# Fetching the rows of eleven chunks by single transfers of SyncE and ScalarE instead of by gathers of POOL

### What does this kernel compute?

```python
for t in range(3):
    msg = relu(x[src] @ W_e[t].T + b_e[t])          # per edge
    msg = where((edge_type == t)[:, None], msg, 0)
    parts.append(segment_sum(msg, dst, num_segments=N))
agg = concatenate([relu(x)] + parts, axis=1)        # N x 512
for t in range(3):
    updated = where((node_type == t)[:, None], agg @ W_n[t].T + b_n[t], updated)
out = layernorm(x + updated + x)
```

### What does the change do?

In 11 of the 45 iterations (8, 15, ..., 43 and 11, 18, ..., 39) POOL leaves out the last of its 16 gathers. The 128 rows of that gather are fetched ahead of time by 128 transfers of one row (512 bytes), 19 in an iteration, from SyncE's queue for six chunks and from ScalarE's for five, into buffers of two slots. Each transfer's row number is loaded into a register. To have the row numbers in one partition, SyncE writes 11 columns of the index tile to DRAM and reads them back before the first iteration. ScalarE issues its transfers in parts of 6, 6 and 7, before the masks, before the root and after it.

```diff
+SIDE_EVERY, SIDE_QUOTA, SIDE_SLOTS = 7, 19, 2
+SYNC_AT = [8 + SIDE_EVERY * s for s in range(6)]
+SCALAR_AT = [11 + SIDE_EVERY * s for s in range(5)]
...
+        def fetch_side(engine, first, last, at, places, slots, got):
+            e = first
+            while e < last:
+                s = e // P
+                end = min(last, (s + 1) * P)
+                if e == s * P and s >= SIDE_SLOTS:
+                    engine.wait_ge(group_summed, NG * at[s - SIDE_SLOTS] + NG)
+                _, starts = nc.values_load_multi_w_load_instructions(
+                    places[0:1, e:end], engines=(engine.engine,), min_val=0,
+                    max_val=N * T - 1, skip_runtime_bounds_check_because="rows of the table")
+                for i, start in enumerate(starts):
+                    p = e - s * P + i
+                    engine.dma_start(slots[p:p + 1, s % SIDE_SLOTS, :], table[bass.ds(start, 1), :]
+                                     ).then_inc(got[s % SIDE_SLOTS], 16)
+                e = end
...
+            sp.wait_ge(setup_copied, KEY_UNIT)
+            rows, cols = side_columns(SYNC_AT, 0)
+            sp.dma_start(rows, cols, allow_slow_non_contiguous=True).then_inc(side_out, 16)
+            rows, cols = side_columns(SCALAR_AT, len(SYNC_AT))
+            sp.dma_start(rows, cols, allow_slow_non_contiguous=True).then_inc(side_out, 16)
+            sp.wait_ge(side_out, 32)
+            sp.dma_start(side_row[:, :], side_dram[0:len(SYNC_AT) * P].rearrange("(a c) -> a c", a=1)
+                         ).then_inc(side_in, 16)
+            sp.dma_start(first_i[0:1, 0:len(SCALAR_AT) * P],
+                         side_dram[len(SYNC_AT) * P:len(SIDE_AT) * P].rearrange("(a c) -> a c", a=1)
+                         ).then_inc(side_in, 16)
+            sp.wait_ge(side_in, 32)
             for j in range(1, NI):
...
                 iteration(j)
+                fetch_side(sp, (j - 1) * SIDE_QUOTA, min(j * SIDE_QUOTA, len(SYNC_AT) * P), SYNC_AT, side_row, sync_side, sync_got)
...
                     for slot in range(GC * g, GC * g + GC):
+                        if j in SIDE_AT and slot == CT - 1:
+                            continue
...
+                if j == 1:
+                    act.wait_ge(side_in, 32)
+                if j > 0:
+                    side_part(0)
                 if fin:
                     mask_selfs(j - 1)
                     finish_x(j - 1, first=isinstance(j, int) and j == 1)
+                if j > 0:
+                    side_part(1)
                 if j > 1:
                     finish_sd(j - 2)
...
+                if j > 0:
+                    side_part(2)
...
+                    rows = msg[:, GC * g + c, :]
+                    if side_of is not None and c == GC - 1:
+                        rows = side_rows(side_of)
```

More of the change, by code:

```diff
@@ L106 @@
 assert NB * XB == NT - 1 and NB == 12
+SIDE_EVERY, SIDE_QUOTA, SIDE_SLOTS = 7, 19, 2
+SYNC_AT = [8 + SIDE_EVERY * s for s in range(6)]
+SCALAR_AT = [11 + SIDE_EVERY * s for s in range(5)]
+SIDE_AT = SYNC_AT + SCALAR_AT
+assert SIDE_QUOTA * SIDE_EVERY >= P and max(SIDE_AT) < NI - 1
 AGG = (0, 1, 2)
@@ L119, in build @@
     table = nc.dram_tensor("message_table", [N * T, D], F32, kind="Internal").ap()
+    side_dram = nc.dram_tensor("side_rows", [len(SIDE_AT) * P], I32, kind="Internal").ap()
     stats_dram = nc.dram_tensor("stats_row", [ROWS + HR], F32, kind="Internal").ap()
@@ L191, in build @@
         msg = tab[:, :, :, :].rearrange("p a j c -> p (a j c)")[:, 0:CT * D].rearrange("p (c d) -> p c d", d=D)
+        side_row = sb("side_row", [1, len(SYNC_AT) * P], I32)
+        sync_side = sb("sync_side", [P, SIDE_SLOTS, D])
+        scalar_side = sb("scalar_side", [P, SIDE_SLOTS, D])
         we_raw = sb("we_raw", [P, T, D])
@@ L252, in build @@
         group_summed, added = sem("group_summed"), sem("added")
+        side_out, side_in = sem("side_out"), sem("side_in")
+        sync_got = [sem(f"sync_got{a}") for a in range(SIDE_SLOTS)]
+        scalar_got = [sem(f"scalar_got{a}") for a in range(SIDE_SLOTS)]
         self_got = [sem(f"self_got{a}") for a in range(2)]
@@ L310, in self_rows, with side_columns @@
             return xg[0:min(P, N - tile * P), first:first + T, :]
+        def side_columns(at, out_at):
+            first, n = 2 * at[0] + 1, len(at)
+            low = first - (2 * SIDE_EVERY - 1)
+            cols = idx_t[:, low:low + 2 * SIDE_EVERY * n, :].rearrange("p (s b) c -> p s b c", b=2 * SIDE_EVERY)
+            return (side_dram[out_at * P:(out_at + n) * P].rearrange("(s p) -> p s", p=P),
+                    cols[:, :, 2 * SIDE_EVERY - 1:2 * SIDE_EVERY, HC - 1:HC].rearrange("p s b c -> p (s b c)"))
+        def fetch_side(engine, first, last, at, places, slots, got):
[13 more added lines that the diff above has]
+                e = end
         def load_x(engine, b, par):
@@ L666, in iteration, with side_part @@
                     finish_x(extra, 1, first=extra == 0)
+                def side_part(part, parts=3):
+                    first = (j - 1) * SIDE_QUOTA
+                    fetch_side(act, min(first + part * SIDE_QUOTA // parts, len(SCALAR_AT) * P),
+                               min(first + (part + 1) * SIDE_QUOTA // parts, len(SCALAR_AT) * P),
+                               SCALAR_AT, first_i, scalar_side, scalar_got)
                 if early:
                     early_copy(j)
+                if j == 1:
+                    act.wait_ge(side_in, 32)
+                if j > 0:
+                    side_part(0)
                 if fin:
@@ L1220, in early_sum, with side_rows, sum_group @@
                 ins.then_inc(e_summed, 1)
-            def sum_group(nth, g, ending=False):
+            def side_rows(j):
+                at, slots, got = ((SYNC_AT, sync_side, sync_got) if j in SYNC_AT else
+                                  (SCALAR_AT, scalar_side, scalar_got))
+                s = at.index(j)
+                pe.wait_ge(got[s % SIDE_SLOTS], 16 * P * (s // SIDE_SLOTS + 1))
+                return slots[:, s % SIDE_SLOTS, :]
+            def sum_group(nth, g, ending=False, side_of=None):
                 for c in range(GC):
+                    rows = msg[:, GC * g + c, :]
+                    if side_of is not None and c == GC - 1:
+                        rows = side_rows(side_of)
                     if ending and c == GC - 1:
                         pe.wait_ge(last_gathered, 16)
-                    ins = pe.matmul(sums_bank(nth), msg[:, GC * g + c, :], hot[:, GC * g + c, :],
+                    ins = pe.matmul(sums_bank(nth), rows, hot[:, GC * g + c, :],
                                     start=(c == 0), stop=(c == GC - 1))
@@ L1286, in iteration @@
                     ending = last and g == NG - 1
-                    pe.wait_ge(gathered[g], GC * 16 * j + (GC - 1 if ending else GC) * 16)
-                    sum_group(nth, g, ending)
+                    by_pool = GC * (j + 1) - (sum(i <= j for i in SIDE_AT) if g == NG - 1 else 0)
+                    pe.wait_ge(gathered[g], (by_pool - ending) * 16)
+                    sum_group(nth, g, ending, j if j in SIDE_AT and g == NG - 1 else None)
                     if j > 1 and g == 0:
```

### What does the profiler show before the change?

How to read it: one execution, slowest core, us unless ns; L and a number is a source line. 1 busy time by engine, 2 the same in 40 slices (tenths; PEclk the granted TensorE clock), 3 DMA queues, 4 the chain that set the end, 5 groups by cost and what they waited for, 6 DMA issues and landing times.

```text
span 1157.7 us, 9120 instructions
## 1 busy us (share of the span) xinstructions
PE 716.5 (62%) x2671; PEld 488.1 (42%) x2671; DVE 503.4 (43%) x1187; ACT 132.3 (11%) x350; POOL 754.6 (65%) x808
## 2 busy tenths in 40 slices
PE   5572267667566756765676577656666754476636
PEld 3241145445344534443454444444444443254424
DVE  4498744453344335433543453345334422243414
ACT  2274001000000100010001000100010000011101
POOL 7676667666666666666666666666666666566662
PEclk9586666767766776777668667777776676688867
DMA  7475132122122121221221221212212222122221
GB/s 202 129 239 157 46 48 75 44 70 71 48 64 71 48 68 50 64 71 43 70 70 48 66 71 47 70 44 71 70 46 77 70 81 71 41 67 68 55 54 28
DMA packets 52797, 83.75 MB, mean 72 GB/s; under 512 B 15203, under 2 KB 34832, under 8 KB 52750
## 3 DMA queue, kind: packets, MB, share of 16 engines
q0 software_dynamic: 25312, 51.89, 18.1%
q1 hardware_dynamic: 24878, 27.41, 7.4%
q10 hardware_dynamic: 2560, 3.88, 1.3%
HBM read 70.32 MB, written 12.80 MB: 72 GB/s over the span
## 4 chain that ended last, share of the span: by engine, by line
another core or an unknown queue 42%; DVE 26%; PE 15%; issue 12%; POOL 2%; DVEq 1%; DMA 1%; ACT 1%; SPq 0%; ACTq 0%
PE ps L1226 6%; DVE acc L934 4%; DVE h L1003 4%; DVE work L926 3%; PE ps L1258 3%; PE ps L1259 3%; PE ps L1267 2%; POOL tab L511 2%; DVE esel L978 1%; DVE emsg L974 1%; DVE tab L873 1%; DVE ps L971 1%; PE ps L1164 1%; DVE bnst L1006 1%
## 5 line engine op out<-in xcount | busy, mean ns | idle before, releaser
L511 POOL DMA_INDIRECT tab<-message_table,idx_t x720 | 679.2, 943 | 351.6 <-issue 206.2
L1226 PE MATMUL ps<-work,tab 128*128 128x126 f32 x1440 | 276.6, 355 | 213.1 <-DVE acc L934 193.2
L1226 PEld LDWEIGHTS ps<-work,tab 128*128 128x128 f32 x1440 | 262.6, 264 | 278.4 <-DVE acc L934 212.9
L926 DVE TENSOR_TENSOR work<-key_t,ps 128x504 f32<-128x504 f32 x180 | 120.2, 669 | 535.9 <-remote 445.8
L1267 PE MATMUL ps<-wn_t,stage 128*128 128x384 f32 x294 | 148.8, 630 | 36.0 <-DVE stage L1030 21.0
L1208 PE MATMUL ps<-we_t,xst 128*128 128x384 f32 x142 | 74.0, 610 | 59.6 <-issue 45.1
L1258 PE MATMUL ps<-bn_row,ones 1*128 1x384 f32 x98 | 70.6, 816 | 47.7 <-DVE mv L1008 37.1
L1267 PEld LDWEIGHTS ps<-wn_t,stage 128*128 128x128 f32 x294 | 65.5, 253 | 70.5 <-issue 39.9
L507 POOL DMA_INDIRECT xg<-in_x,esrc_t x67 | 69.3, 1034 | 29.4 <-issue 18.1
L1259 PE MATMUL ps<-wn_t,stage 128*128 128x384 f32 x98 | 72.8, 842 | 0.0
L934 DVE TENSOR_TENSOR acc<-ps,acc 128x126 f32 x216 | 61.0, 283 | 24.2 <-PE ps L1226 9.3
(11 more groups left out here) (167 smaller groups left out, 518.4 us busy)
## 6 DMA issues: line engine op xcount, KB each, us to landing
tab<-message_table,idx_t POOLq DMA_INDIRECT x720
message_table<-tab SPq DMA_DIRECT2D x24, 384.0 KB
wn_raw<-message_table SPq DMA_DIRECT2D x22, 384.0 KB
xg<-in_x SPq DMA_DIRECT2D x11, 256.0 KB
work<-in_x ACTq DMA_DIRECT2D x10, 256.0 KB
out<-xg SPq DMA_DIRECT2D x10, 256.0 KB
xg<-in_x,esrc_t POOLq DMA_INDIRECT x67
wn_raw<-in_L_gnn_W_n ACTq DMA_DIRECT2D x1, 768.0 KB
```

Source lines behind the costliest of these rows:

```text
L511: pool.indirect_dma_start(msg[:, slot, :], None, table, bass.IndirectOffsetOnAxis(ap=rows, axis=0)).then_inc(signal, 16)
L926: dve.tensor_tensor(hot[:, n * g:n * g + n, :], keys.broadcast_to((P, n, T * WIN)), iota_ps.rearrange("p (o c) -> p o c", o=1).broadcast_t ...
L1226: ins = pe.matmul(sums_bank(nth), msg[:, GC * g + c, :], hot[:, GC * g + c, :], start=(c == 0), stop=(c == GC - 1))
```

### How long did it take before?

| | before |
|---|---|
| median of three runs (lowest to highest) | 1162.32 us (1157.96 to 1162.91) |
| profiled execution, its span | 1159.63 us, 1157.7 us |
| busy: TensorE, VectorE, ScalarE, POOL | 716.5, 503.4, 132.3, 754.6 us |
| gathers from the message table | 720, 943 ns each, 679.2 us busy |
| idle time of POOL before these gathers | 351.6 us, of which 206.2 ended by "issue" |
| software DMA queue, hardware DMA queue | 25,312 and 24,878 packets |

### What was predicted before the run?

The prediction took POOL to set the pace, at 22.84 us an iteration. From 1162.3 us it took 13.7 for 11 gathers and added 4 for the start: about 1152.5 us, range 1143 to 1176.

### Did it help?

Slower: a run takes 6.1% more time than it did.

The change makes the kernel slower: 1231.26 us in place of 1159.99 us in runs side by side on one chip, a ratio of 1.0608 (95% interval 1.0579 to 1.0637), about 71 us more. The profiled execution spans 1236.0 us. TensorE's granted clock is nearly the same, 0.714 of full speed in place of 0.719.

What follows compares the result with a forecast made beforehand.

Steps and rivals of the forecast that it cites:

- POOL sets the pace, and a gather is worth 1.25 us.: POOL's gathers in the steady part: each of the 11 left out gives 1.25 us, 13.7 us in all.
- SyncE has nothing else that is urgent.: SyncE's queue in the steady part: the added transfers delay nothing urgent there, so no cost was put down.
- The price of a transfer.: Single-row transfers on the other queues: 0.45 to 0.75 us each with register loads, 9 to 14 us for 19.
- ScalarE's parts.: ScalarE's parts of 6, 6 and 7: only the middle can be late, about 1 us for the root; VectorE has slack.
- The start.: Before SyncE's first finishing-stage load: writing the indices out and reading them back loses about 4 us after slack, paid once.
- The way to the other side.: ScalarE's fetches at about 1.15 us outlast 34 iterations by about 1 us each: some 1186 us; slower by over 0.5%: 0.24.

### Why was the prediction wrong?

**The main cause.** SyncE's queue is full, and the loads of finishing tiles stand behind its transfers. In an iteration it has 19 transfers of a row, mostly 18 to 20 us in the profile of the changed kernel, and some 4 us of register loads ahead of them: about 24 us, where the iteration had taken 22.84. The loads of finishing tiles come 98.6 us apart in place of 91.4 for four iterations. TensorE waits 132.1 us in ten waits for these late loads, and with it the sums behind that matmul and POOL's buffers. With SyncE's transfers alone the kernel took 1.063 times the time of before, with ScalarE's alone 1.005, with half of SyncE's transfers beside ScalarE's 1.011, and with all transfers but the loads of finishing tiles moved to ScalarE's queue 1.024. In this last run SyncE hardly waited for TensorE any more (10.7 us once) and still needed 98.7 us for four iterations, so its queue is full by itself.

**POOL sets the pace, and a gather is worth 1.25 us.** Right. With the 11 gathers left out and nothing in their place the kernel took 0.9883 of its time, 13.6 us less (interval 8.9 to 18.2); 13.7 had been counted. The change saves what it set out to save, and the transfers cost 6.1 + 1.2 = 7.3 per cent, about 85 us on 1160.

**"SyncE has nothing else that is urgent."** So the prediction said, and this is the step that failed: it put the cost on SyncE's queue at nothing. It priced 19 transfers at 9 to 14 us and set them against the iteration for ScalarE, but for SyncE it never added up the iteration or looked at what stands behind the transfers in program order. SyncE's waits were long before (835.1 us in its waits for TensorE, ahead of the loads of message rows) because it came early, and that lead was what got every load of finishing tiles there in time. After the change these waits are 61.0 and 9.8 us, and the lead is spent.

**The price of a transfer.** The prediction's estimate was 0.45 to 0.75 us with its register load, taken from ten issues of the start. Gathers of `x` rows ran beside those, one per 1.25 us for the most part, but the issues stood alone or in twos. In the changed kernel, too, a lot beside full gathers began with three transfers at 0.44 to 0.49 us each (from 407.16 us) and slowed down behind them. With few gathers the estimate holds for a whole lot: with a quarter of the gathers 19 transfers took 7.6 to 7.8 us, and with some 4.3 us of register loads that is 0.63 us each. Beside the full gathers it is about 24 / 19 = 1.26 us. The term was too small by a factor of two for the place where it was used; by this arithmetic SyncE would have needed 14 us at most at the price estimated and would have kept its lead. That the stretching comes and goes with the gathers is measured; by which path is not. The Trainium skill says in "DMA: Bandwidth & Descriptors", section "Why a DMA increments its semaphore by 16 and not by 1", that a transfer issued by SyncE or ScalarE runs on the k lowest-numbered of the 16 DMA engines, and that k is 1 for an access of the shape [1, 1]. The trace agrees as far as it goes: the instructions carry the shape [1, 1] with elements of 512 bytes, and ScalarE's queue holds 3,840 packets in place of 2,560, two for each of its 640 transfers, too few for 16 engines. The Trainium skill says in "DMA: Bandwidth & Descriptors", section "Queues, rings and completion order", that a DMA engine takes turns between the queues packet by packet. Together this would put all 1,408 transfers on one DMA engine, in turns with its share of every gather; the records don't name the DMA engine, so no run shows it.

**ScalarE's parts.** Expected late by about 1 us in front of the root, without effect. With ScalarE's transfers alone its transfers too stretched to over 1 us at times (seven in 10.24 us), the idle time before the root rose from 3.34 to 6.93 us in one iteration, and the 6 us that five gathers should save turned into a loss of 0.5 per cent. So the term was too small here too, but it isn't the main cause. In that run TensorE waited 89.1 us for ScalarE's copies to `stage` (29.1 us before) and POOL idled 370.5 us before its gathers (351.6 before); that the delay takes this path from ScalarE to POOL fits these waits, but was not followed step by step.

**The start.** About 4 us were put down for the round trip of the indices. The first tile's variance came 5.5 us later than before; with the gathers left out and this round trip kept, a gain of 13.6 us was still there. Its interval, 8.9 to 18.2 us, leaves room for the 4 us, so what the start costs at the end stays open.

**The way to the other side.** The prediction's strongest rival to its own forecast was named on the wrong queue: a transfer of 1.15 us that fills ScalarE's iteration, for some 1186 us. The size of the transfer was near the mark (1.26 us), and a full queue is what happened, but on SyncE, and the price was higher since TensorE waits for loads that stand behind the transfers.

### What carries over to other kernels?

A queue that waits most of the time may be living on its lead: before giving it work, add up its issues, register loads and waits for one iteration against the iteration itself, and look at what stands behind the new work in program order. Time-critical loads belong ahead of bulk work or on another queue; moving them alone gave back 3.7 of 6.1 per cent here. Price an issue from a stretch with the same traffic as the place where it will run, and with as many issues in a row, and price a row-by-row copy of a gather by all its rows: 128 issues of 0.41 to over 1 us each replaced a gather of 1.25 us.

### What was not expected of the hardware?

Issues of single rows from SyncE and ScalarE are slowed by the indirect gathers of POOL, while POOL's own time for a gather stays the same (944 ns, 943 before). With a quarter of the gathers a transfer took 0.41 us and its register work at most 728 ns on SyncE; with all of them the steps come at 0.70 us in long stretches, register steps included, with single ones up to 1447 ns. In one stretch the slow steps lasted 2.5 us beyond POOL's work on its last gather. And 46 loads of up to 19 row numbers into SyncE's registers took 3.8 us each in the median, 1.5 us for the 106 shorter ones of ScalarE: the 3.8 us before a lot of 19 transfers are half of what the transfers themselves take with few gathers beside them (7.6 to 7.8 us).
